# The last group of edges as three tiles of 112 rows instead of four of 84 in a two-layer graph network

## What was changed

The last group is laid out as three tiles of 112 rows, edge 3p+k of the group on partition p of tile k. Every loop over the tiles of a group takes its number of tiles and of rows from the group (4 and 128, or 3 and 112 for the last), and so the last group's transfers, transposes and products are three instead of four, and its indirect transfers name 112 rows. The semaphore targets are counted accordingly. Columns of indices are copied out of PSUM in two copies instead of one, the first for the last group. The last group's part of hop1 and hop2 is stored by a DMA of its own, ahead of that of the other group of its batch, and hop2's part is loaded so too.

```diff
-ETAIL = (E - (G - 1) * GROUP) // TILES
+LAST_TILES = -(-(E - (G - 1) * GROUP) // P)
+LAST_ROWS = (E - (G - 1) * GROUP) // LAST_TILES
+COUNTED = TILES * (G - 1) + LAST_TILES
+def tiles_of(g):
+    return LAST_TILES if g % G == G - 1 else TILES
+def rows_of(g):
+    return LAST_ROWS if g % G == G - 1 else P
+def spots(g, k):
+    return slice(k, rows_of(g) * tiles_of(g), tiles_of(g))
...
             def save_hop(bq):
                 n = groups_in(bq % EB)
                 hold(hop_ready, last_step(bq) + 1)
-                sp.dma_start(edge_rows(hop1 if bq < EB else hop2, bq % EB, n), grouped(zb[bq % 2], n)).then_inc(
-                    hop_stored[bq % 2], 16)
+                hop = hop1 if bq < EB else hop2
+                if bq % EB == EB - 1:
+                    n -= 1
+                    sp.dma_start(last_rows(hop), flat(zb[bq % 2][0:LAST_ROWS, n * TILES:n * TILES + LAST_TILES, :])).then_inc(
+                        hop_stored[bq % 2], 16)
+                sp.dma_start(edge_rows(hop, bq % EB, n), grouped(zb[bq % 2], n)).then_inc(hop_stored[bq % 2], 16)
...
             def sources(g):
...
-                for k in range(TILES):
-                    gather(XS[b % XS_N][:, q * TILES + k, :], xaug_d, src_i[:, k, g:g + 1], xs_gathered[b % XS_N][q])
+                p = rows_of(g)
+                for k in range(tiles_of(g)):
+                    gather(XS[b % XS_N][0:p, q * TILES + k, :], xaug_d, src_i[0:p, k, g:g + 1], xs_gathered[b % XS_N][q])
...
             def results(g):
                 pool.wait_ge(out_ready, g + 1)
                 settle(pool)
-                for k in range(TILES):
-                    scatter(out, sidx_i[:, k, g:g + 1], o_rows[g % O_N][:, k, :], results_scattered[g // BATCH % 3])
+                p = rows_of(g)
+                for k in range(tiles_of(g)):
+                    scatter(out, sidx_i[0:p, k, g:g + 1], o_rows[g % O_N][0:p, k, :], results_scattered[g // BATCH % 3])
...
-            for t in range(TILES * G):
+            for t in range(COUNTED):
                 pe.wait_ge(s_hot, t + 1)
...
+            V.memset(frec[:, :, :, G - 1:G], 1.0)
...
+            def copy_columns(to, bank):
+                column = ps[:, bank, 0:TILES * G].rearrange("p (k g) -> p k g", g=G)
+                V.tensor_copy(to[0:LAST_ROWS, 0:LAST_TILES, G - 1:G], column[0:LAST_ROWS, 0:LAST_TILES, G - 1:G])
+                return V.tensor_copy(to[:, :, 0:G - 1], column[:, :, 0:G - 1])
```

More of the change, by code:

```diff
@@ L21 @@
 EP = G * GROUP
-ETAIL = (E - (G - 1) * GROUP) // TILES
+LAST_TILES = -(-(E - (G - 1) * GROUP) // P)
+LAST_ROWS = (E - (G - 1) * GROUP) // LAST_TILES
 APART = 8
-DEFAULT = EP
+DEFAULT = E
 FAR = 1 << 20
@@ L43 @@
 RUN = 4
-assert N == (NB - 1) * ROWS + NTAIL * BT and E == (G - 1) * GROUP + ETAIL * TILES
+COUNTED = TILES * (G - 1) + LAST_TILES
+assert N == (NB - 1) * ROWS + NTAIL * BT and E == (G - 1) * GROUP + LAST_ROWS * LAST_TILES
 STEPS = 2 * G
@@ L47, with tiles_in, sources_before, own_before @@
 BYTES = {F32: 4, I32: 4, U32: 4, F16: 2, BF16: 2}
+def tiles_of(g):
[4 more added lines that the diff above has]
+    return slice(k, rows_of(g) * tiles_of(g), tiles_of(g))
+def tiles_in(batch):
+    return sum(tiles_of(g) for g in range(BATCH * batch, BATCH * batch + groups_in(batch)))
 def ends_before(n):
     at = TURN.index(n)
-    return sum(groups_in(TURN[t]) * TILES for t in range(at % 3, at, 3))
+    return sum(tiles_in(TURN[t]) for t in range(at % 3, at, 3))
 def all_ends(k):
-    return sum(groups_in(n) * TILES for n in TURN[k::3])
+    return sum(tiles_in(n) for n in TURN[k::3])
 def all_sources(n):
-    return TILES * sum(groups_in(bq % EB) > n % BATCH for bq in range(n // BATCH, 2 * EB, XS_N))
+    return sources_before(2 * EB, n // BATCH, n % BATCH)
+def sources_before(end, k, q):
+    return sum(tiles_of(BATCH * (bq % EB) + q) for bq in range(k, end, XS_N) if q < groups_in(bq % EB))
+def own_before(end, n):
+    return sum(tiles_of(g) for g in range(n, end, Y_N))
+def results_before(end, k):
+    return sum(tiles_in(b) for b in range(k, end, 3))
+def hop_stores(end, k):
+    return sum(1 + (bq % EB == EB - 1) for bq in range(k, end, 2))
 def groups_in(batch):
@@ L118, in gnn @@
         xaug_d = nc.dram_tensor("xaug_d", (N, W), F32).ap()
-        hop1 = nc.dram_tensor("hop1", (EP + P * APART, D), F32).ap()
-        hop2 = nc.dram_tensor("hop2", (EP + P * APART, D), F32).ap()
+        hop1 = nc.dram_tensor("hop1", (DEFAULT + P * APART, D), F32).ap()
+        hop2 = nc.dram_tensor("hop2", (DEFAULT + P * APART, D), F32).ap()
         xsrc_d = nc.dram_tensor("xsrc_d", (EB * P, BT * W), F32).ap()
@@ L323, in edge_rows, with last_rows @@
             return ap[r0:r0 + rows * GROUP].rearrange("(g p k) f -> p g (k f)", p=P, k=TILES)
+        def last_rows(ap):
+            return ap[(G - 1) * GROUP:E].rearrange("(p k) f -> p (k f)", k=LAST_TILES)
         def node_rows(ap, b):
@@ L401, in save_ends @@
                 m, k = groups_in(n) * TILES, TURN.index(n) % 3
-                hold(xd_gathered[k], 16 * (ends_before(n) + m))
+                hold(xd_gathered[k], 16 * (ends_before(n) + tiles_in(n)))
                 sp.dma_start(xdst_d[n * P:(n + 1) * P, 0:m * D], flat(xdrow[k][:, 0:m, :])).then_inc(xd_stored[k], 16)
@@ L430, in save_sources @@
                 for k in range(n):
-                    sp.wait_ge(xs_gathered[b % XS_N][k], 64 * (b // XS_N + 1))
+                    sp.wait_ge(xs_gathered[b % XS_N][k], 16 * sources_before(b + 1, b % XS_N, k))
                 settle(sp)
@@ L458, in load_own3 @@
                     hold(summed, BATCH * (b - XB_N + 1))
+                if b == EB - 1:
+                    n -= 1
+                    sp.dma_start(flat(HB[k][0:LAST_ROWS, n * TILES:n * TILES + LAST_TILES, :]), last_rows(hop2)).then_inc(
+                        xb_loaded[k], 16)
                 sp.dma_start(grouped(HB[k], n), edge_rows(hop2, b, n)).then_inc(xb_loaded[k], 16)
@@ L465, in load_edges3 @@
                 v = cat[k][:, :, D:2 * D].rearrange("p (g k) f -> p g k f", k=TILES)
[L466 to L473, removed]
+                for g in range(n):
+                    g0, p, m = BATCH * b + g, rows_of(BATCH * b + g), tiles_of(BATCH * b + g)
+                    rows = edge_attr[g0 * GROUP:g0 * GROUP + p * m].rearrange("(p k) f -> p k f", k=m)
+                    sp.dma_start(v[0:p, g, 0:m, :], rows).then_inc(ec_loaded[k], 16)
             def load_masks3(b):
@@ L520, in _ @@
             for n in range(2):
-                sp.wait_ge(hop_stored[n], 16 * EB)
+                sp.wait_ge(hop_stored[n], 16 * hop_stores(2 * EB, n))
             settle(sp)
@@ L535, in _ @@
             for k in range(3):
-                sp.wait_ge(results_scattered[k], 16 * all_ends(k) + 64 * sum(groups_in(b) for b in range(k, EB, 3)))
+                sp.wait_ge(results_scattered[k], 16 * (all_ends(k) + results_before(EB, k)))
         @block.gpsimd
@@ L570, in ends @@
                 settle(pool)
-                for t in range(groups_in(n) * TILES):
+                for t in range(tiles_in(n)):
                     g, k = divmod(t, TILES)
+                    p = rows_of(BATCH * n + g)
                     if n == 0 and t == TILES:
@@ L575, in ends @@
                         settle(pool)
-                    index = first_idx[:, BATCH * n + g, k:k + 1] if n < 2 else dst_i[:, k, BATCH * n + g:BATCH * n + g + 1]
-                    gather(xdrow[at % 3][:, t, :], x, index, xd_gathered[at % 3])
+                    index = first_idx[:, BATCH * n + g, k:k + 1] if n < 2 else dst_i[0:p, k, BATCH * n + g:BATCH * n + g + 1]
+                    gather(xdrow[at % 3][0:p, t, :], x, index, xd_gathered[at % 3])
             def sources(g):
@@ L595, in hops @@
                 settle(pool)
-                for k in range(TILES):
-                    gather(XS[bq % XS_N][:, q * TILES + k, 0:D], hop1, slots_i[:, g, k:k + 1], xs_gathered[bq % XS_N][q])
+                p = rows_of(g)
+                for k in range(tiles_of(g)):
+                    gather(XS[bq % XS_N][0:p, q * TILES + k, 0:D], hop1, slots_i[0:p, g, k:k + 1],
+                           xs_gathered[bq % XS_N][q])
             for n in range(EARLY):
@@ L608, in _ @@
             for n in range(2):
-                pool.wait_ge(hop_stored[n], 16 * len(range(n, EB, 2)))
+                pool.wait_ge(hop_stored[n], 16 * hop_stores(EB, n))
             pool.wait_ge(s_def, 32)
@@ L615, in _ @@
             for n in range(2):
-                pool.wait_ge(hop_stored[n], 16 * EB)
+                pool.wait_ge(hop_stored[n], 16 * hop_stores(2 * EB, n))
             def own(g):
@@ L621, in own @@
                 settle(pool)
-                for k in range(TILES):
-                    gather(Y[g % Y_N][:, k, :], hop2, slots_i[:, g, k:k + 1], hop2_gathered[g % Y_N])
+                p = rows_of(g)
+                for k in range(tiles_of(g)):
+                    gather(Y[g % Y_N][0:p, k, :], hop2, slots_i[0:p, g, k:k + 1], hop2_gathered[g % Y_N])
```

(81 more changed lines are left out.)

## The program it belongs to

```python
# x (100000, 64) f32; src, dst (50000,) int32, dst sorted; edge_attr (50000, 64) f32
def gcn_conv(x, W, b):                       # segment_sum of gathered rows
    return segment_sum((x @ W)[src], dst, n_nodes) + b

def layer0(x):
    return gcn_conv(relu(gcn_conv(x, W1, b1)), W2, b2)

def layer1(x, edge_attr):
    e = edge_attr @ W_e + b_e
    h = concatenate([x[dst], x[src], e]) @ W_pre + b_pre
    deg = clip(cnt, 1)
    mean, mn, mx = segment mean, min and max of h over dst (0 for a node without an edge)
    std = sqrt(relu(segment_sum(h * h) / deg - mean * mean) + EPS)
    agg = concatenate([mean, mn, mx, std])
    out = concatenate([x, agg, agg * (log_deg / avg_log), agg * (avg_log / log_deg)])
    return (out @ W_post + b_post) @ W_lin + b_lin

x = x + layer0(relu(layernorm(x)))
x = x + layer1(relu(layernorm(x)), edge_attr)
```

## Where the time went without the edit

| what | before |
|---|---|
| median of 3 runs | 2487.47 us |
| the profiled execution's own time | 2487.02 us |
| its span | 2484.7 us |
| PE busy | 1945.9 us (78%), 8910 instructions |
| DVE busy | 1677.6 us (68%), 7419 instructions |
| ACT busy | 1286.8 us (52%) |
| POOL (GpSimd) busy | 1884.5 us (76%), 1970 instructions |
| POOL in the slices of the span | 7 tenths in each of 40 |
| idle stretches of POOL, longest | 0.6 us, once, before its first gather |
| other idle stretches of POOL | at most 0.31 us each, about one before each transfer |
| hop1's last store issued / first gather from it (us from the start) | 919.47 / about 938 |
| hop2's last store issued / first gather from it | 1450.6 / about 1481 |
| last result rows written by DVE / first scatter of them | 2464.87 / 2478.18 |

### Its profile

How to read it: one execution, slowest core, us unless ns; L and a number is a source line. 1 busy time by engine, 2 the same in 40 slices (tenths; PEclk the granted TensorE clock), 3 DMA queues, 4 the chain that set the end, 5 groups by cost and what they waited for, 6 DMA issues and landing times. The chain is left out here.

```text
span 2484.7 us, 36490 instructions
## 1 busy us (share of the span) xinstructions
PE 1945.9 (78%) x8910; PEld 1515.0 (61%) x8910; DVE 1677.6 (68%) x7419; ACT 1286.8 (52%) x3671; POOL 1884.5 (76%) x1970
## 2 busy tenths in 40 slices
PE   3899100999999974999898937998787878787875
PEld 1222100777777763777777725887676767676765
DVE  4999411777777753666666618998686867677773
ACT  0000231777777752444444418887576767676752
POOL 7777777777777777777777777777777777777777
PEclk9999555555555555555555558999898989898988
DMA  6421895455554552474444334344342424333210
GB/s 133 134 55 52 305 407 181 120 150 153 143 150 142 142 152 69 124 218 116 116 117 121 106 96 112 119 125 116 85 124 78 124 80 121 84 117 84 78 36 20
DMA packets 236520, 310.77 MB, mean 125 GB/s; under 512 B 120880, under 2 KB 164055, under 8 KB 236310
## 3 DMA queue, kind: packets, MB, share of 16 engines
q1 hardware_dynamic: 134302, 194.49, 24.0%
q0 software_dynamic: 62720, 61.82, 12.1%
q10 hardware_dynamic: 39288, 52.13, 6.3%
HBM read 194.26 MB, written 116.75 MB: 125 GB/s over the span
## 5 line engine op out<-in xcount | busy, mean ns | idle before, releaser
L560 POOL DMA_INDIRECT out_dram<-xdrow,sidx_i x392 | 386.3, 986 | 119.4 <-issue 117.9
L556 POOL DMA_INDIRECT Y<-hop,slots_i x392 | 377.4, 963 | 119.5 <-issue 118.8
L556 POOL DMA_INDIRECT XS<-hop,slots_i x392 | 370.0, 944 | 119.5 <-issue 115.5
L556 POOL DMA_INDIRECT XS<-xaug_d,src_i x392 | 369.9, 944 | 119.5 <-issue 116.4
L556 POOL DMA_INDIRECT xdrow<-in_x_dram,dst_i x360 | 347.9, 966 | 109.7 <-issue 109.7
L655 PEld LDWEIGHTS ps<-w,S 65*128 65x128 f32 x1568 | 385.5, 330 | 0.2
L655 PE MATMUL ps<-w,S 65*128 65x64 f32 x1568 | 382.1, 422 | 0.0
L1225 DVE TENSOR_TENSOR_SCAN S<-kp,S,ps 64x512 f32<-64x512 bf16 x194 | 244.9, 1263 | 182.3 <-PE ps L740 182.3
L895 ACT ACTIVATE h<-XD,shift,rstd 128x64 f32<-128x64 f32 x784 | 278.6, 428 | 0.0
L655 PE MATMUL ps<-f_xn,r 128*128 128x192 f32 x784 | 251.9, 403 | 4.1 <-DVE t L1325 3.3
L655 PE MATMUL ps<-w_pair,dT 128*128 128x128 f32 x784 | 239.5, 461 | 0.0
(11 more groups left out here) (229 smaller groups left out, 3955.0 us busy)
## 6 DMA issues: line engine op xcount, KB each, us to landing
xaug_d<-xa ACTq DMA_DIRECT2D x48, 520.0 KB, 11.5
XD<-in_x_dram SPq DMA_DIRECT2D x48, 512.0 KB, 5.0
hop<-zb SPq DMA_DIRECT2D x48, 512.0 KB
out_dram<-XD SPq DMA_DIRECT2D x48, 512.0 KB, 5.4
masks<-masks_d SPq DMA_DIRECT2D x24, 1024.0 KB
xl<-in_x_dram ACTq DMA_DIRECT2D x36, 512.0 KB, 9.6
xsrc_d<-XS SPq DMA_DIRECT2D x24, 520.0 KB, 5.3
XSb<-xsrc_d SPq DMA_DIRECT2D x24, 520.0 KB, 4.0
```

The source lines that it names most:

```text
L556: pool.indirect_dma_start(dest, None, table, bass.IndirectOffsetOnAxis(ap=index.bitcast(U32), axis=0)).then_inc(done, 16)
L560: pool.indirect_dma_start(table, bass.IndirectOffsetOnAxis(ap=index.bitcast(U32), axis=0), source, None, bounds_check=N - 1, oob_is_err=Fa ...
```

## Expected

GpSimd's queue of 1960 indirect transfers was taken to bound the kernel from first gather to last scatter. From 2487.5 us, 6.3 for five transfers and 0.3 for fewer rows gave 2480.9 us, range 2479.2 to 2483.0.

## On the chip

About level: a run takes 0.28% less time than it did.

The changed kernel takes 2479.61 us, the median of 9 runs (2478.76 to 2480.70), and the kernel before took 2486.02 us beside it (9 runs). By the medians that is 6.4 us less. The ratio of the two kernels is 0.9972, with a 95% interval of 0.9962 to 0.9981, which means at most 9.4 and at least 4.7 us less.

The account below looks back on a forecast made before the run.

Parts of the forecast that it names:

- The five transfers: In GpSimd's queue: one transfer fewer of each kind, ends 1.27, sources 1.25, first hop 1.25, second hop 1.27, result 1.29, together 6.3 us.
- All other engines: Outside GpSimd: nothing another engine does ends a wait of any length, so faster arithmetic is worth nothing.
- The term of the sum that was off: Start of the sum: 2487.5 us for the kernel before, from which 6.3 and 0.3 us were taken.
- over 0.2% faster: Whole kernel: a time below 2482.5 us, given a chance of 0.86.
- The last results: End of the kernel: written 13 us before their scatter, of which the shift takes 5, so the end stays with GpSimd.
- The store of the widened table: Ahead of the sources' gathers: last store issued at 383.1 us; its chain loses one of 392 counting tiles, hardly moves.
- the narrowest place: Ahead of the sources: store issued at 383.1 us, slowest landing 26.1 us, gathers begin at 412.0, leaving 2.8 us.
- the rival: Ahead of the sources' gathers: new copies or instruction forms push stores some 8 us late, GpSimd stands still; time 2489 us.
- The new store of the first hop's rows: Added store of hop1: issued some 18 us before the gathers that need it.
- The 30 us for the second hop: Added store of hop2: issued some 30 us before the gathers that need it.
- the fifteen transfers that name 112 rows instead of 128: Last group's remaining transfers: 0.12 us each, 1.8 us in all if busy time went by rows; 0.3 us counted.

## Afterwards

### Why the prediction was right in its cause, and which steps failed

The main cause of the gain, 6.4 us (2486.02 to 2479.61, ratio 0.9972, interval 0.9962 to 0.9981), is that GpSimd issues five indirect transfers fewer in a queue that never stands still for more than 0.31 us once its first gather has started. Leaving those five out of the kernel before, with nothing else of the new layout, gave 2480.38 us against 2486.39, which is 6.0 us (3.2 to 8.2).

What held:

- The five transfers were summed at their busy time and the 0.30 us idle before each, 1.25 to 1.29 us apiece, to 6.3 us. The measured 6.4 us for five is 1.28 each, and with 48 more scatters left out 53 transfers gave 68.3 us, 1.29 each. In the trace the busy time of POOL fell by 5.7 us and the idle time before its transfers by 1.5 us.
- All other engines were said to lie off the path. After the change no wait of POOL is over 0.3 us but the 0.6 us ahead of its first gather. PE is busy 5.2 us longer and DVE as long as before, and neither counts. PE's busy time is no measure of this change anyway: it was 1945.9 us in the kernel before and 1967.9 us in the same kernel with only the five transfers left out.
- The Trainium skill, page "DMA: Bandwidth & Descriptors", section "Anatomy of one DMA — SWDGE (gpsimd) path", puts a fixed cost of about 2.0 us on a single DMA of GpSimd, most of it the wait for the write to be confirmed. That is not the price here: transfers follow each other by 1.25 to 1.29 us, one left out was worth 1.29 us, and among GpSimd's waits there is none for the completion of a transfer.

Which steps failed:

- The term of the sum that was off is the one it starts from. The forecast of 2480.9 us was 2487.5 less a saving of 6.6, and the changed kernel took 2479.61, 1.3 us less than forecast. The saving was 6.4 us. The 2487.5 was the median of three executions; the nine of the same kernel beside the changed one, those three among them, have a median of 2486.02 us, 1.45 us lower, and its medians beside the other kernels here are 2485.12 to 2487.05 us. With such scatter the forecast of over 0.2% faster is not settled either: the ratio gives 0.28%, but its interval reaches down to 0.19%.
- The last results were known to be written 13 us before their scatter, and the shift of five transfers was to take 5 us of that. It took none: the last rows were written 13.3 us before their first scatter in the kernel before and 13.25 us after the change. This step left out that the other engines move along. With only the five transfers left out of the kernel before, the last rows were written at 2462.22 us, 2.7 us earlier than before and 10.5 us ahead of their scatter at 2472.72, so the shift alone took 2.8 us. In the changed kernel, whose last group has three tiles to multiply instead of four, they were written 5.8 us earlier than before, and that gave the 2.8 us back. The sum is not touched.
- The store of the widened table, ahead of the sources' gathers, was to hardly move. Its last issue came 0.8 us later in the changed kernel (383.9 instead of 383.1 us). In the traces of the five other kernels built on the changed code it came at 384.2 to 385.5 us, and at 382.4 us in the kernel before without the five transfers, so the changed code does issue it later, by 0.8 to 3.1 us. The room in front of the gathers, 2.8 us before, is 2.3 us after by the same reckoning, and -0.3 us in the kernel with 84 rows in 728 transfers, where POOL waited for nothing above 0.3 us there all the same. The reckoning took the slowest landing of the whole stretch for the last store, which is too long: the landings recorded from 382 us on took 9.7 to 13.2 us. So the narrowest place was wider than it was said to be, and the rival, that this chain pushes GpSimd into a wait of some 8 us, would have needed far more delay than the 3 us seen.
- The new store of the first hop's rows was put some 18 us ahead of the gathers that read them, from a first gather at about 938 us, which no row of the trace stood behind. The trace of the kernel before has it at 951.3 us, 31.8 us behind the store's issue at 919.47. After the change the two stores are issued at 918.1 and 918.5 us and the first gather starts at 949.1. The room was larger than said, and the sum is not touched. The 30 us for the second hop held.
- For the fifteen transfers that name 112 rows instead of 128 the prediction counted 0.3 us, with 1.8 us as the bound if the busy part went by rows. No row stood behind the 0.3, and that it came out near is luck. In the trace of the changed kernel the gathers of 112 rows take 0.92 to 0.94 us beside 0.94, and all fifteen together are some 0.2 us shorter. With 112 rows in 728 transfers the kernel took 16.8 us less than the changed one, each compared with its own runs of the kernel before, which is 23 ns each and would be 0.35 us for fifteen. The same page and section of the Trainium skill says that many descriptors can be emitted before their incremental cost shows. The traces agree as far as they go, with a mean of 944 ns for the source gathers of 128 rows and 920 to 940 ns for those of 112.

The last results and their scatters, before: the last rows that DVE writes, and the first scatter of them (time order, start us, duration us):

```profile
2464.87 0.42 DVE L1335 TENSOR_TENSOR xdrow<-t,t 128x256 f32<-128x256 f32 x1
2478.18 0.97 POOL L560 DMA_INDIRECT out_dram<-xdrow,sidx_i  x1 [0.30 <-issue]
```

After:

```profile
2459.12 0.42 DVE L1404 TENSOR_TENSOR xdrow<-t,t 128x256 f32<-128x256 f32 x1
2472.37 0.97 POOL L606 DMA_INDIRECT out_dram<-xdrow,sidx_i  x1 [0.30 <-issue]
```

And in the kernel before without the five transfers:

```profile
2462.22 0.42 DVE L1358 TENSOR_TENSOR xdrow<-t,t 128x256 f32<-128x256 f32 x1
2472.72 0.97 POOL L583 DMA_INDIRECT out_dram<-xdrow,sidx_i  x1 [0.30 <-issue]
```

The first-hop stores and the first gathers that read them, before (tile hop, 880 to 960 us; duration ns least/median/most, first and last start us):

```profile
L556 POOL DMA_INDIRECT XS<-hop,slots_i x7: 940/944/947, 951.3 to 958.8; - x7
L439 SPq DMA_DIRECT2D hop<-zb x3: 370/370/371, 892.7 to 919.5; - x3
```

And after, tile hop, 880 to 960 us, with the last group's own store as the third line:

```profile
L602 POOL DMA_INDIRECT XS<-hop,slots_i x9: 940/945/962, 949.1 to 959.1; - x9
L486 SPq DMA_DIRECT2D hop<-zb x3: 370/370/424, 893.3 to 918.5; - x3
L484 SPq DMA_DIRECT2D hop<-zb x1: 326/326/326, 918.1 to 918.1; - x1
```

### What to carry to other kernels

When one engine issues indirect transfers back to back from start to end, price a change by the number of transfers times one step of that queue (busy plus idle before), here 1.25 to 1.29 us, and count rows for almost nothing: 16 rows fewer gave 23 ns. Pack rows so that the partly filled last group needs the fewest transfers. Read the start of each stage from a row of the trace: the start of the first-hop gathers, taken without one, was 13 us off. When the queue that sets the time gets shorter, expect the engines that wait for it to move with it, and do not charge the whole shift to the room behind them. For a saving of a few us, take the time before from executions beside the changed ones: the median of three was 1.45 us off here.

### What the runs showed that was not expected

The changed code with the last group as four tiles of 84 has long executions that neither the kernel before (28 executions beside those two kernels, 2483.59 to 2487.69 us) nor the three tiles of 112 show. With 84-row transfers 8 of 12 executions took 2497.77 to 2632.44 us. With 128-row transfers 4 of 6 took 2631.26 to 2632.80 us, at a mean granted clock of 0.704 to 0.706 instead of 0.718. With three tiles of 112 all 9 lie within 2478.76 to 2480.70 us, and a kernel with 728 transfers of 84 rows, the last group in three tiles, has none either (2463.96 to 2467.48 us in 4). The count of transfers alone is not the cause, as the kernel before issues 1960 too, and 84-row transfers are not needed for it. What is left, products, copies and stores of 84 rows in the changed code, or that code together with 1960 transfers, was not taken apart.

The other surprise is that 84 rows are no cheaper than 112 in a transfer: 2464.76 us against 2463.87 us with 728 of them.
